# Scatters of POOL held back by PE's progress in a graph kernel

**Trace summary.** The page is one execution under the profiler, slowest core; times in us unless marked ns, Lnnn a source line. Parts: engine busy times, 40 slices in busy tenths (PEclk is TensorE's granted clock), DMA queues, the critical chain, the costliest instruction groups (busy, mean ns, idle before and its releaser), DMA issues.

```text
span 10816.2 us, 266700 instructions
## 1 busy us (share of the span) xinstructions
PE 6417.2 (59%) x100278; PEld 5569.8 (51%) x100279; DVE 4776.5 (44%) x7168; ACT 3992.4 (37%) x6938; POOL 4088.1 (38%) x4193
## 2 busy tenths in 40 slices
PE   5444444444444444444444444445999979999999
PEld 4333333333333333333333333335888879999998
DVE  5444444444444444444444443448999940111000
ACT  3333333333333333333333333335888820000333
POOL 2444444444444444444444444443888820000000
PEclk6666666666666666666666666667999989999999
DMA  6444444444444444444444444445999978888998
GB/s 172 141 146 146 143 143 140 142 138 146 144 144 146 147 144 142 139 137 142 145 146 147 147 142 138 145 148 180 317 317 317 316 247 265 275 279 273 195 204 178
DMA packets 1738803, 1964.50 MB, mean 182 GB/s; under 512 B 897469, under 2 KB 1403119, under 8 KB 1737791
## 3 DMA queue, kind: packets, MB, share of 16 engines
q1 hardware_dynamic: 1337520, 1347.06, 43.2%
q10 hardware_dynamic: 300646, 448.79, 12.1%
q0 software_dynamic: 100000, 158.60, 4.7%
HBM read 1258.29 MB, written 618.65 MB: 174 GB/s over the span
## 4 chain that ended last, share of the span: by engine, by line
PE 38%; another core or an unknown queue 25%; issue 13%; DVE 8%; ACT 8%; ACTq 3%; DMA 2%; POOL 1%; SPq 1%; DVEq 1%; POOLq 0%
PE pG L2174 7%; PE pT L2057 6%; ACT stg L2431 4%; PE pG L2013 3%; PE pT L2061 2%; PE pT L2174 2%; PE pG L2024 2%; PE pG L2226 2%; PE pR L2174 2%; PE pG L2022 2%; PE pG L2213 2%; DVE msum L1825 2%; ACT dfar L2398 1%; PE pG L2138 1%
## 5 line engine op out<-in xcount | busy, mean ns | idle before, releaser
L1359 POOL DMA_INDIRECT recB<-rec,qpos x3125 | 3046.9, 975 | 4294.4 <-issue 3403.0
L2057 PE MATMUL pT<-soh,doh 128*128 128x128 bf16 x10600 | 1771.6, 268 | 3412.7 <-ACT stg L2431 3032.7
L2431 ACT CAST stg<-pT 128x512 fp8e4<-128x512 f32 x2650 | 1499.7, 585 | 3989.4 <-remote 3050.9
L2057 PEld LDWEIGHTS pT<-soh,doh 128*128 128x128 bf16 x10600 | 1027.9, 117 | 3642.7 <-ACT stg L2431 3154.7
L1641 DVE TENSOR_TENSOR rec<-pG,wN 128x480 f32<-128x480 f32 x314 | 205.5, 654 | 2252.6 <-PE pG L2013 2241.9
L1628 DVE TENSOR_TENSOR soh<-smd,pG 128x1280 bf16<-128x1280 bf16 x530 | 432.5, 816 | 1314.4 <-remote 866.9
L2061 PE MATMUL pT<-car,qidb 128*128 128x256 fp8e4 x2597 | 925.1, 356 | 0.0
L2138 PE MATMUL pG<-mpl,doh 128*128 128x144 bf16 x10388 | 764.3, 227 | 34.0 <-POOL mpl L1380 25.0
L1628 DVE TENSOR_TENSOR doh<-dm,pG 128x2560 bf16<-128x2560 bf16 x530 | 782.7, 1477 | 1.5 <-ACT dm L2509 0.9
L1628 DVE TENSOR_TENSOR doh<-smd,pG 128x2560 bf16<-128x2560 bf16 x530 | 783.1, 1478 | 0.0
L2138 PEld LDWEIGHTS pG<-mpl,doh 128*128 128x128 bf16 x10388 | 666.0, 96 | 63.6 <-POOL mpl L1380 49.1
(11 more groups left out here) (266 smaller groups left out, 14329.2 us busy)
## 6 DMA issues: line engine op xcount, KB each, us to landing
recB<-zt ACTq DMA_DIRECT2D x102, 2425.5 KB
brec<-recB SPq DMA_DIRECT2D x477, 495.0 KB
erec<-recB SPq DMA_DIRECT2D x477, 495.0 KB, 5.5
cl<-cA SPq DMA_DIRECT2D x80, 2560.0 KB, 10.8
cA<-stg ACTq DMA_DIRECT2D x530, 320.0 KB
cl<-cA SPq DMA_DIRECT2D x40, 2720.0 KB, 11.1
drow<-dlD SPq DMA_DIRECT2D x157, 640.0 KB, 5.8
srowB<-srD SPq DMA_DIRECT2D x265, 320.0 KB, 5.8
```

The source lines that it names most:

```text
L1359: p.indirect_dma_start(recF, bass.IndirectOffsetOnAxis(ap=qpos[:, s, c:c + 1], axis=0), rec[:, s, c, :], None).then_inc(s_sc[s], 16)
L2057: ins = t.matmul(bank[:, h * 256 + b * 128:h * 256 + b * 128 + 128], doh[:, o, 2 * e + b, h * 128:(h + 1) * 128], soh[:, o, 2 * e + b, :], ...
L2431: a.copy(stg[:, o, :, e * 256:(e + 1) * 256], B8[6 + (g * 5 + e) % 2][:, :].rearrange("p (h x) -> p h x", h=2), saturate=False).then_inc(e ...
```

**Old kernel.**

| | before |
|---|---|
| median of 3 runs | 10917.33 us (10912.69 to 10930.52) |
| the profiled execution's own time | 10818.04 us |
| its span | 10816.2 us |
| PE busy | 6417.2 us (59%) |
| DVE busy | 4776.5 us (44%) |
| ACT busy | 3992.4 us (37%) |
| POOL busy | 4088.1 us (38%), of which the scatters 3046.9 us in 3125 issues |
| granted TensorE clock, mean | 0.737 |

**Reference program.**

```
h = relu(layernorm(x)); x = x + segment_sum(edge_weight * h[dst], src) @ W + bias
h = relu(layernorm(x)); x = x + (1 + eps) * h + segment_sum(relu(h[src] + edge_attr), dst)
h = relu(layernorm(x))
w = dinv[src] * dinv[dst]            # degrees with self loops, over src
x = x + A(A(h)),  A(h)[r] = sum over edges and loops of w * h[dst]
h = relu(layernorm(x))
x = x + segment_sum(h[src] * norm, dst)
```

**Patch.** In front of scatters 4, 8, 12 and 16 of a slot, POOL waits until PE has made a given number of pieces, counted from the first group that PE treats in this slot. Chunks 0 and 1 stay without these waits.

```diff
+            PACE = {0: {4: 6, 8: 10, 12: 12, 16: 15}, 1: {4: 7, 8: 10, 12: 14, 16: 15},
+                    2: {4: 10, 8: 14, 12: 15, 16: 16}}
+
+            def paced(K, s, c):
+
+                back, g = SUMMED[s][1]
+                hold(p, e_ca, ((K - back) * JG + g) * 5 + PACE[s][c])
+
-            def scatter(K, s, first=False):
+            def scatter(K, s, first=False, pace=False):
...
                 for c in range(15 if first else 0, SB):
+                    if pace and c in PACE[s]:
+                        paced(K, s, c)
                     p.indirect_dma_start(recF, bass.IndirectOffsetOnAxis(ap=qpos[:, s, c:c + 1], axis=0),
                                          rec[:, s, c, :], None).then_inc(s_sc[s], 16)
 
             scatter(0, 2, True)
-            with p.Fori(1, NK) as K:
+            for s in range(3):
+                scatter(1, s)
+            with p.Fori(2, NK) as K:
                 for s in range(3):
-                    scatter(K, s)
+                    scatter(K, s, pace=True)
```

**After the run.** Run time went down by 10.5%.

The change took 9767.77 us (median of 4 runs, 9757.76 to 9789.74) against 10923.19 us before (10912.69 to 10930.52): a ratio of 0.8946, 95% interval 0.8928 to 0.8963, so 1155 us less. The lower end of the predicted range was 10120 us.

A forecast was written before the change was run, and what follows sets the result against it. The scattering stage was taken as bound by PE and ACT held up while many scatters are outstanding, and by the gap carrying the rest. Of 870 us (17 us a chunk, 51 chunks), about half, 420 us, gave 10500 us, range 10120 to 10950.

The forecast's parts named there:

- slots would end 8, 6 and 3 us earlier: Scattering stage: cutting bursts ends slots about 8, 6 and 3 us earlier, 17 us a chunk, 870 us over 51 chunks.
- The halving: Scattering stage: about half of the 870 us, 420 us, was taken, because each short burst may stall PE too.
- three places of a chunk: Where POOL runs ahead and pauses: mostly before scatter 8 of slot 2 and scatter 12 of slots 0 and 1.
- stall first some 4 us into the burst: Burst starting at 3076.2: casts first stall some 4 us in, so four scatters overlap with work running that long.
- The stall and not the bandwidth: Scattering bursts: DMA engines are only 0.23 to 0.42 busy, so bandwidth isn't what holds PE back.
- the gap to pay for its pauses: Behind POOL's 20 scatters of a slot: over 20 us of gap in which POOL can pay for the pauses.
- The later stages: Stages after the scattering were expected to stay as they are.
- scatters outstanding: Scattering stage: PE and ACT are held up while many scatters are outstanding; ACT loses 69.8 us of 155 us.
- The strongest case against: Stall goes with every scatter, so pauses win nothing: 2 us per slot, 153 slots, about 11220 us; chance of slower 0.18.
- Its other half: Slots 0 and 1 wait for all 15 pieces; the last four scatters fall into the next slot's opening, 2 us per slot.

**Why the prediction was wrong.**

The prediction was 10500 us, with a range down to 10120; 9767.77 us were measured. The direction and the place were right, the size was not.

**The main cause of the outcome.** While POOL issues its indirect scatters back to back, one every 1.26 us, the increments by which PE tells ACT that a piece is ready arrive late: by 0.01 us in the median with no scatter about, by 1.3 us behind the first four of a burst, by 12.6 us behind the fifth to twelfth. ACT and PE wait for each other by these increments. The change cuts most bursts of 20 into bursts of 4 and 8, so that 101 pieces fall behind a fifth or later scatter instead of 430, and the lags of all pieces add up to 3909 us instead of 6764. ACT's idle time of unknown release fell from 3050.9 to 1547.8 us, and the scattering stage, from its first to its last scatter, from 7264 to 6220 us. That the cut does it, and not the waiting for PE, was shown by replacing the waits with pauses of fixed length (a ratio to before of 0.8837, where the change has 0.8946), by keeping one wait in front of an uncut burst (0.9791), and by spreading the same pauses over all scatters (0.8383).

**The step that failed.** The prediction counted that slots would end 8, 6 and 3 us earlier, 17 us of a chunk or 870 us in all, and then took about half of it, 420 us, "because each short burst may stall PE too". The profile gives 1044 us for this stage, 20.5 us of each of the 51 chunks with waits. The halving was the error, and the count itself was 17% short. Short bursts do stall PE: pieces behind a first to fourth scatter lag by 2.3 us in the mean with the change, and half of ACT's idle time of this kind is left (1547.8 us). But a piece behind the fifth to eighth scatter of a long burst had lagged by 13.9 us in the mean, and nothing had to be taken off. The likely reason for the shortfall is that pauses were expected mostly at three places of a chunk, before scatter 8 of slot 2 and scatter 12 of slots 0 and 1. POOL stopped for more than 1 us at eight places, so the bursts became much shorter than that. The prediction doesn't say how it came to 8, 6 and 3 us, so no run can show which of the three was how much too small.

One reading was off as well. The casts were said to stall first some 4 us into the burst that starts at 3076.2. The cast at 3082.01 stands behind 3.74 us of idle time, so that stall began at 3078.3, 2.1 us in, while the second scatter was being issued. Four scatters in a row are not free.

**What was right.** The stall and not the bandwidth bound the stage: with 4 bytes per record instead of 396 the kernel before took 10894.71 us, practically as long (one run). POOL did have the gap to pay for its pauses: 1494 us of waiting for PE appeared, the median gap between two slots' scatters shrank from 20.4 to 4.2 us, and the stage still ended 1044 us earlier. The later stages stayed, 3473.6 against 3456.8 us.

**What was right for a wrong reason.** The prediction held the "scatters outstanding" responsible. The DMA engines were done with them early: over the whole run before, the last packet of a scatter (32 packets each, taken in their order) ended 0.9 us behind its issue in the median, 2.8 us or less for nine in ten, and 7.3 us at most. In the kernel with a short pause in front of each scatter, where PE's increments came at once, it was 1.9 us in the median, so more was on its way there and not less. In the burst that starts at 3076.2 the last scatter was issued at 3100.22 and its landing stood in the semaphore records at 3102.31, yet ACT waited until 3104.55. The run with 4 bytes shows that the amount of data doesn't matter. Waits until the scatters had landed did help (a ratio of 0.9077), but as pauses: fixed ones, with no look at the landings, helped more.

**The other side.** The strongest case against, that the stall goes with every scatter and not with the length of a burst, gave 11220 us. It is refuted by the same 20 short instructions of POOL per slot in three layouts: all in one pause 0.9604, in four 0.8837, in twenty 0.8383. Its other half, that slots 0 and 1 would wait for all 15 pieces before scatter 16 and push the last four scatters into the next slot, didn't come either: POOL stopped there for more than 1 us in none of the 51 chunks.

The change also leaves a good deal on the table, and by the same cause. Its waits are on numbers of pieces that PE has often reached, so that bursts of 8 and 12 remain. In one such burst of 12, PE worked 6.27 us of 16.1, in a split one 9.20 of 16.8. Yet most of the lag that is left, 3163 of 3909 us, lies behind the first four scatters of a burst. Only the even spacing of one scatter per 1.7 us took it away (417 us of lag are left there).

**What to carry to other kernels.**

Look for engines that all stand still while POOL issues indirect DMAs back to back, with the DMA engines little used and a release that the profile can't name. Then put some 0.7 us of other POOL work between the scatters, before shaping any wait on another engine's progress: the plain spacing gave 16% here and the tuned waits 11%. No other spacing was tried, so the best one is open. An engine with slack doesn't have to be fast, but it may have to be even.

**What the runs showed of the hardware.**

- An indirect scatter of 128 rows holds POOL for 0.96 us, with 0.30 us to the next, whether a row has 396 bytes or 4 (mean 975 and 974 ns). At one per 1.26 us increments of PE were late by 12.6 us in the median behind the fifth to twelfth; at one per 1.7 us, in runs of any length, by 0.02 us, and ACT stood idle ahead of its casts for 632 us instead of 3981.
- SP can be slowed as well while a burst lasts. The issue of the same load took 0.33 us outside one and 0.70 us inside, as two lines of SP's timeline before show, and in the same burst several of SP's register and semaphore instructions took 0.68 to 0.72 us. It isn't so each time: of the 51 issues of this load that start within a burst 18 took over 0.6 us, and the median is 0.33 us.

```profile
3060.32 0.33 SPq L2623 DMA_DIRECT2D hw<-hT  x1
...
3092.47 0.70 SPq L2623 DMA_DIRECT2D hw<-hT  x1
```

- The Trainium skill, "DMA: Bandwidth & Descriptors", section "SWDGE vs HWDGE vs iDMA", says that for DMAs issued from POOL software on a Q7 core writes the descriptors, where hardware does it for those of SP and ACT. No run here shows the cores. The runs show that the number and spacing of the scatters, and not their bytes, disturb the others; by what path inside the chip they do it stays open.
